# The first pair's chunk products moved into the iteration before, with all four value projections ahead of them

### Which function is being tuned?

```python
h = table[ids] @ up.T                                    # 32 sequences x 512 tokens x 192
x = layernorm(h)
Q, K, V = xpos(x @ Wq), xpos(x @ Wk), x @ Wv             # 6 heads, 128 for Q and K, 64 for V
scores = (Q @ K.T) * 128 ** -0.5 * decay_mask            # causal decay, no softmax
out = scores @ V                                         # then group norm per head, times silu(x @ Wg)
h = h + (groupnorm(out) * silu(x @ Wg)) @ Wo
h = h + ffn(layernorm(h))                                # 192 -> 768 -> 192, gelu; 6 class rows take another path
```

### What was edited?

The values of all four chunks are projected in the iteration before, between the scores of the last pair and the residual. The first pair's chunk products follow directly behind the last pair's outputs, and VectorE sums them between the channel statistics and the head moments of the last pair. As the last pair's outputs still read the old values, the new values of the last two heads are first put into a tile of their own, `v_last`, and copied over at the start of the next iteration. The first projection of the second pair's keys also moves into the iteration before, its rotary products go ahead of the second layer norm's statistics, and the group-norm moments of the last pair go ahead of its output projections.

```diff
-    jobs = [value(2), value(3), rotary(1, 0)] + turned[0] + [rotary(1, 1), sums[0]]
+    jobs = turned[0] + [rotary(1, 1)]
...
-    jobs += [states[2], rotary(0, 1, NEXT)] + scores[2] + [rotary(0, 2, NEXT), rotary(0, 3, NEXT), outs[2], gn(2)]
-    jobs += [value(0, NEXT), value(1, NEXT)]
+    jobs += [states[2], rotary(0, 1, NEXT)] + scores[2] + [value(t, NEXT) for t in range(NT)] + [rotary(0, 2, NEXT), rotary(0, 3, NEXT), outs[2], sums[0], gn(2)]
+    jobs += [rotary(1, 0, NEXT)]
...
# ScalarE
                 if t == 0 and later(i):
+                    act.wait_ge(s_o, NP * (i - 1) + 2)
+                    act.wait_ge(s_vlast, i)
+                src, last = bank_of("v_ready", t), VC - 2 * DV
+                nc.scalar.activation(v[:, t, 0:last], src[:, 0:last], ACT.Copy)
+                nc.scalar.activation(v_last[:, t, :], src[:, last:VC], ACT.Copy).then_inc(s_v, 1)
+
+            def v_last_pair(i):
+                act.wait_ge(s_v, NT * (i + 1))
+                if later(i):
                     act.wait_ge(s_o, NP * i)
-                nc.scalar.activation(v[:, t, :], bank_of("v_ready", t)[:, 0:VC], ACT.Copy).then_inc(s_v, 1)
+                nc.scalar.activation(v[:, :, VC - 2 * DV:VC], v_last[:, :, :], ACT.Copy).then_inc(s_vlast, 1)
...
+                v_last_pair(i)
                 keep_embeddings(i)
-                v_evac(i, 2)
-                v_evac(i, 3)
...
                 state_evac(i, 2)
+                if has_next:
+                    v_evac(i + 1, 0)
                 gn_apply(i, 1)
                 if has_next:
+                    for t in range(1, NT):
+                        v_evac(i + 1, t)
                     swap_halves(i + 1, 0, 0)
                     swap_halves(i + 1, 0, 1)
                 att_evac(i, 2)
-                if has_next:
-                    v_evac(i + 1, 0)
-                if has_next:
-                    v_evac(i + 1, 1)
...
# TensorE
-                project_v(i, 2)
-                project_v(i, 3)
-                project(i, 1, 0)
                 turn_keys(i, 0)
                 project(i, 1, 1)
-                key_values(i, 0)
                 scores(i, 0, 0)
...
                 scores(i, 2, 1)
+                if has_next:
+                    for t in range(NT):
+                        project_v(i + 1, t, NEXT)
                 residual(i, 0)
...
                 outputs(i, 2)
+                if has_next:
+                    key_values(i + 1, 0, NEXT)
                 if has_back:
                     second_layer(b, 3)
+                gn_moments(i, 2)
                 out_project(i, 0, (0, 1))
-                gn_moments(i, 2)
-                if has_next:
-                    project_v(i + 1, 0, NEXT)
                 out_project(i, 1, (0, 1))
+                if has_next:
+                    project(i + 1, 1, 0, NEXT)
                 residual(i, 1)
                 out_project(i, 2, (0, 1))
                 out_project(i, 3, (0, 1))
-                if has_next:
-                    project_v(i + 1, 1, NEXT)
...
# VectorE
+                rotary(i, 1, 0)
                 if has_back:
                     statistics_ln2(b)
-                rotary(i, 1, 0)
-                if has_back:
                     shift_ln2(b)
                 rotary(i, 1, 1)
-                state_sums(i, 0)
                 mask(i, 0)
...
                 channel_statistics(i, 2)
+                if has_next:
+                    state_sums(i + 1, 0)
                 head_moments(i, 2)
```

More of the change, by code:

```diff
@@ L53, in ring_jobs @@
     turned = [[("k_t_ready", 2 * p + j, 2 * NP, 0) for j in range(2)] for p in range(NP)]
-    sums = [("state_sums", 3 * p + 2, 3 * NP, 0) for p in range(NP)]
+    sums = [("state_sums", 3 * p + 2, 3 * NP, 0 if p else NEXT) for p in range(NP)]
     states = [("state_ready", p, NP, 0) for p in range(NP)]
@@ L153, in build @@
         v = sb("v", [P, NT, VC])
+        v_last = sb("v_last", [P, NT, 2 * DV])
         gate = sb("gate", [P, NP, T])
@@ L224, in build @@
         s_v = sem("v_ready")
+        s_vlast = sem("v_last_pair_ready")
         s_tanh = sem("gate_tanh")
@@ L737, in _ @@
                 swap_halves(0, 0, j)
-            v_evac(0, 0)
-            v_evac(0, 1)
+            for t in range(NT):
+                v_evac(0, t)
             act.wait_ge(s_const, N_CONST)
@@ L865, in turn_keys, with key_values @@
                     last.then_inc(s_T, 1)
-            def key_values(i, p):
+            def key_values(i, p, turn=0):
                 pe.wait_ge(s_rot, NE * NP * i + NE * p + 2)
@@ L871, in key_values @@
                     pe.wait_ge(s_v, NT * (i + 1))
-                o = take(pe, i, "state_sums", 3 * p + 2)
+                if p == 2:
+                    pe.wait_ge(s_vlast, i + 1)
+                o = take(pe, i - turn, "state_sums", 3 * p + 2)
                 for c in range(NT - 1):
@@ L1032, in body @@
                 outputs(i, 2)
+                if has_next:
+                    key_values(i + 1, 0, NEXT)
                 if has_back:
                     second_layer(b, 3)
+                gn_moments(i, 2)
                 out_project(i, 0, (0, 1))
-                gn_moments(i, 2)
+                out_project(i, 1, (0, 1))
                 if has_next:
-                    project_v(i + 1, 0, NEXT)
-                out_project(i, 1, (0, 1))
+                    project(i + 1, 1, 0, NEXT)
                 residual(i, 1)
@@ L1077, in _ @@
                 project(0, 0, e, NEXT)
-            project_v(0, 0, NEXT)
-            project_v(0, 1, NEXT)
+            for t in range(NT):
+                project_v(0, t, NEXT)
+            key_values(0, 0, NEXT)
+            project(0, 1, 0, NEXT)
             pe.wait_ge(s_const, N_CONST)
@@ L1377, in _ @@
                 rotary(0, 0, e)
+            state_sums(0, 0)
             dve.wait_ge(s_const, N_CONST)
```

### What does the profiler show before the change?

How to read it: one execution, slowest core, us unless ns; L and a number is a source line. 1 busy time by engine, 2 the same in 40 slices (tenths; PEclk the granted TensorE clock), 3 DMA queues, 4 the chain that set the end, 5 groups by cost and what they waited for, 6 DMA issues and landing times.

```text
span 1668.1 us, 38471 instructions
## 1 busy us (share of the span) xinstructions
PE 1607.0 (96%) x12676; PEld 1447.9 (87%) x12676; DVE 1360.9 (82%) x3105; ACT 883.0 (53%) x1618; POOL 736.9 (44%) x678
## 2 busy tenths in 40 slices
PE   6799999999999999999999999999999999999988
PEld 3689998888999888999988899988889998889877
DVE  2888888888888888888888888888888888888852
ACT  3455555555555555555565555556555555555533
POOL 1544445444444544444454444444444444444310
PEclk9899999999999999999999999999999999999999
DMA  8000000000000000000000000000000000000042
GB/s 224 4 5 13 12 10 8 13 8 13 13 11 11 8 13 8 13 13 10 12 8 9 12 13 13 10 13 8 8 13 13 13 10 8 13 8 13 10 131 80
DMA packets 45092, 34.40 MB, mean 21 GB/s; under 512 B 10320, under 2 KB 40976, under 8 KB 44880
## 3 DMA queue, kind: packets, MB, share of 16 engines
q1 hardware_dynamic: 40976, 29.94, 6.5%
q0 software_dynamic: 4096, 4.20, 1.4%
HBM read 21.24 MB, written 12.88 MB: 20 GB/s over the span
## 4 chain that ended last, share of the span: by engine, by line
PE 85%; DVE 8%; issue 3%; ACT 3%; DMA 1%; POOL 0%; ACTq 0%; DVEq 0%; POOLq 0%
PE resid L959 15%; PE ring L895 11%; PE resid L926 7%; PE ring L947 6%; PE ring L907 6%; PE ring L911 4%; PE ring L949 4%; PE ring L864 4%; PE ring L876 3%; PE ring L831 3%; PE ring L832 3%; PE ring L827 3%; PE ring L828 2%; PE ring L937 2%; DVE rot_c L1201 2%
## 5 line engine op out<-in xcount | busy, mean ns | idle before, releaser
L514 POOL TENSOR_TENSOR q_t<-rot_c,rot_s 128x512 f32<-128x512 f32 x192 | 245.1, 1277 | 273.6 <-DVE rot_s L1202 270.1
L514 POOL TENSOR_TENSOR kr<-rot_c,rot_s 128x512 f32<-128x512 f32 x192 | 243.9, 1277 | 229.3 <-DVE rot_s L1197 229.3
L959 PE MATMUL resid<-fc,hid 128*128 128x192 f32 x1536 | 271.1, 329 | 0.0
L959 PEld LDWEIGHTS resid<-fc,hid 128*128 128x128 f32 x1536 | 249.4, 190 | 8.1 <-issue 5.3
L674 ACT ACTIVATE hid<-ring,fc_b 128x512 f32<-128x512 f32 x192 | 132.1, 688 | 149.5 <-PE ring L949 146.0
L895 PE MATMUL ring<-q_t,k_t 128*128 128x128 f32 x1536 | 190.5, 277 | 0.0
L895 PEld LDWEIGHTS ring<-q_t,k_t 128*128 128x128 f32 x1536 | 179.3, 192 | 5.8 <-issue 5.5
L614 ACT ACTIVATE k_t<-ring 128x512 f32<-128x512 f32 x192 | 104.5, 598 | 146.8 <-PE ring L864 146.8
L947 PE MATMUL ring<-x_t,fc_hi 128*128 128x512 f32 x576 | 177.6, 417 | 1.4 <-DVE x_t L1292 1.4
L596 ACT ACTIVATE v<-ring 128x384 f32<-128x384 f32 x128 | 59.4, 490 | 189.0 <-PE ring L839 189.0
L1202 DVE TENSOR_TENSOR rot_s<-rot_s,sin_q 128x512 f32<-128x512 f32 x192 | 153.6, 800 | 0.0
(11 more groups left out here) (157 smaller groups left out, 3490.3 us busy)
## 6 DMA issues: line engine op xcount, KB each, us to landing
out<-res SPq DMA_DIRECT2D x32, 192.0 KB, 2.0
out<-res SPq DMA_DIRECT2D x32, 96.0 KB
out<-res SPq DMA_DIRECT2D x32, 91.5 KB
emb<-in_table,ids POOLq DMA_INDIRECT x128
sin_q<-in_sin_t SPq DMA_DIRECT2D x6, 256.0 KB, 7.1
sin_k<-in_sin_t SPq DMA_DIRECT2D x3, 512.0 KB, 6.8
sin_k<-in_ain_t SPq DMA_DIRECT2D x4, 384.0 KB, 5.1
sin_q<-in_ain_t SPq DMA_DIRECT2D x4, 384.0 KB, 6.7
```

The lines of the kernel that those rows point to most:

```text
L514: nc.gpsimd.tensor_tensor(o, rot_c[:, n % 3, :], rot_s[:, n % 3, :], ALU.add).then_inc(s_rot, 1)
L959: last = mm(hb[t // 2][:, (t % 2) * D:(t % 2 + 1) * D], hid[:, m, t * P:(t + 1) * P], fc2[:, m, :], start=False, stop=m == NF - 1, skip_gr ...
```

### How fast was the old version?

| What | Value |
|---|---|
| median of 3 runs | 1670.2 us |
| the profiled execution's own time | 1669.97 us |
| its span in the profile | 1668.1 us |
| TensorE matmul busy | 1607.0 us (96%) |
| VectorE busy | 1360.9 us (82%) |
| ScalarE busy | 883.0 us (53%) |
| GpSimd busy | 736.9 us (44%) |
| share of the chain that ended last: PE / DVE / ACT | 85% / 8% / 3% |

### What happened to the run time?

The kernel now needs 3.7% more time.

| Kernel | median us | lowest to highest | runs | ratio to before, 95% interval |
|---|---|---|---|---|
| before | 1669.42 | 1668.38 to 1672.67 | 4 | |
| changed | 1732.59 | 1731.17 to 1733.02 | 4 | 1.0373 [1.0355, 1.0391] |

The change makes the kernel slower by 3.7%: 63.2 us, or 2.04 us at each of the 31 handovers from one iteration to the next. The profiled execution of the changed kernel took 1732.73 us, with a span of 1730.6 us. VectorE's busy time rose from 1360.9 to 1412.0 us although it has the same 3105 instructions, so some of them got longer: that is the first hint.

A forecast was written before the change was run, and what follows sets the result against it. It took TensorE to bound the loop's second half and a VectorE and ScalarE chain the way from output projection to moments; savings less returned wait and mask stall were summed to 0.4 us, times 31 12 us: 1659 us, range 1645 to 1674.

The forecast's parts named there:

- What would come back for the power: Chain to the first pair's moments: 0.6 us come back because the layer-norm power is then waited for openly.
- a chain over VectorE and ScalarE: From the end of the output projection to the wait at the first pair's group-norm moments: claimed to bound the loop there.
- the forecast's own gain on the chain: Output projection to first pair's moments: about 2 us of VectorE work leave, 0.6 us come back.
- the part that TensorE bounds: The second half of the loop, where TensorE has almost no gaps; claimed to be bound by TensorE.
- The forecast's gain of 0.4 us per iteration: Whole steady iteration: the forecast's sum, about 0.4 us less, times 31 iterations 12 us.
- TensorE's small saving of 0.3 to 0.5 us: TensorE, per iteration: chunk products directly behind outputs (0.82 for 0.88 us) and three merged projection groups save 0.3 to 0.5 us.
- The feared stall at the mask: Last query projections wait for the last pair's masked scores: some 0.5 us; strongest counter-case 1 us, about 1679 us (slower 0.17).
- ScalarE's swaps of halves: ScalarE, in the counter-case: four value evictions delay its half swaps, with the mask stall 1 us, giving about 1679 us.
- ScalarE's wait for the first pair's outputs: ScalarE's wait of 0.57 us was to shrink because the first pair's outputs come earlier.

### Why was the prediction wrong?

The forecast was a faster kernel at 1659 us; measured were 1732.6 us against 1669.4. The main cause is a pair of collisions between VectorE and GpSimd that the change brought about: two VectorE products of every iteration, each of which reads two tensors from SBUF, are now held by a GpSimd addition that started ahead of them (1.22 us instead of 0.15, and 1.30 us instead of 0.68). The changed kernel with only GpSimd's order altered, so that both products ran beside no addition, took 1679.8 us, and the kernel before took 1668.2 us beside it: of the 63.2 us lost 11.7 us remain. By a sum, and not by a run of their own, these are TensorE work that was moved to the wrong part of the iteration.

- **What would come back for the power was mis-sized.** The forecast said that about 2 us of VectorE work leave the chain from the output projection to the group-norm moments of the first pair, and that 0.6 us come back, as VectorE must then wait openly for the layer-norm power on GpSimd. Back came 1.13 us of this wait, and 1.07 us by which the product behind it grew (the shift of the layer norm, 1.22 us against 0.15). With the rotary product early, GpSimd's addition for the first key half stood ready in the queue when the power ended; it started 0.07 us ahead of the shift and held it until its own end. ScalarE's normalisation waits for the shift, and TensorE's transposes of the normalised tile (the x2 transposes) for that, 1.52 us. With the addition put ahead of the power alone the kernel took 1700.9 us; with the rotary product alone put back between statistics and shift, 1703.9 us; with the shift alone written with one tensor input, beside the same addition, 1712.9 us.
- **A second collision was not seen at all.** Counted from the start of the x2 transposes, GpSimd's gather of the next embeddings ended after 4.44 us in the kernel before and after 5.68 us in the changed one. The addition of the first query stands behind the gather, so it now ran when VectorE's sine product of the second query was due: 1.30 us instead of 0.68. That lengthened the way from the x2 transposes to the moments from 9.54 to 10.20 us. With the first key addition already ahead of the power, moving one of the four gathers up behind the power brought 1700.9 down to 1679.8 us.
- **The path was wrong in its first half.** The forecast let a chain over VectorE and ScalarE bound the whole way from the output projection to the moments. In the kernel before, the chain that ended last ran on TensorE until 843.05 us, and over ScalarE and VectorE only from there to the moments at 848.92. Ahead of the x2 transposes ScalarE was ready 1.41 us early. VectorE work that left this stretch could therefore gain nothing by itself, and from the start of the layer-norm statistics to the normalised tile it is 5.15 us before and 5.08 us with the collisions gone. What shortened the part was the TensorE work that moved out. Without the collisions TensorE's busy time in this part fell by 1.84 us (15.53 to 13.69), but the part only by 1.37 us (16.09 to 14.72), because then TensorE waits 0.47 us ahead of the x2 transposes. That the forecast's own gain on the chain, 2 less 0.6 us, comes to 1.4 us as well is chance.
- **The sum did not charge the moved work.** The forecast named the part that TensorE bounds and then let two value projections, the key projection and the chunk products move into it at no cost. TensorE never idles there, and that part grew from 32.83 to 34.60 us, by 1.77 us. The kernel before had 1.41 us to give in the other part, so the estimate from its own rows is 0.36 us lost per iteration; with the collisions gone 0.39 us were. The forecast's gain of 0.4 us per iteration is also not the sum of its terms: 0.3 to 0.5 us on TensorE and 1.4 us on the chain, less 0.5 us of stall, make 1.2 to 1.4 us. What took it down to 0.4 us it does not say.
- **TensorE's small saving of 0.3 to 0.5 us did not come.** The moved pieces took 2.12 us at their old places (0.85 us for the value projections, 0.47 us for the key projection, 0.80 us for the chunk products), and the part that took them grew by only 1.77 us. But over the whole iteration TensorE was busy for 48.33 us before and for 48.28 us with the collisions gone, so only 0.05 us were saved.
- **The feared stall at the mask did not come.** The forecast put 0.5 us for TensorE's wait for the last pair's masked scores; its own numbers, 2.33 us from the scores to the end of the mask with 1.3 us of work between, would have given 1.0 us. Measured is no wait: four value projections and the residual take 2.15 us, the first query projection behind them starts at 802.83 us and needs only the first half of the mask, and the second starts at 803.32, where the mask ended at 803.09. ScalarE's swaps of halves for the rotary products did come later, and VectorE idles 1.34 us for them, but TensorE does not wait there.
- **ScalarE's wait for the first pair's outputs**, 0.57 us, was to shrink and did not (0.66 us; 0.67 us with the collisions gone). The outputs follow the x2 transposes on TensorE as before: from the start of these to the eviction it is 3.76 us before and 3.80 us after.

That the remaining 0.8% is the moved work is worked out as a sum (0.39 us in each of 31 iterations, 12 us, against 11.7 measured); no run moved that work back alone.

### What carries over to other kernels?

Cut an iteration at the points where the bounding engine waits, and charge moved work to the part in which it lands: it costs its full time where that engine never idles, and what it left gains only as much as the chain there has to give. How much that is can be read beforehand, as the time by which the other engines are ready early; here it was 1.41 us, and 1.77 us of work were moved. Before an operation is moved earlier, look at who consumes its result: that engine is now ready earlier too, and its next instruction may start just ahead of a short one on the critical chain and hold it. An instruction that grows from 0.15 to 1.22 us and ends with another engine's instruction is the sign to look for.

### What did the runs show of the hardware?

- A VectorE product of only four columns with two SBUF tensors was held by a GpSimd addition of 128x512 for nearly all its 1.27 us; that it was so short did not help it. Written with one tensor and a scalar per partition it ran freely (0.58 us for four).
- The kernel before has such collisions too: one of its small group-norm products takes 1.23 us at 819.24, beside a GpSimd addition from 819.19 to 820.45. It lies in the part of the iteration in which TensorE was busy for 32.80 of 32.83 us.
- When GpSimd ended the power that VectorE waited for, its own next queued addition started ahead of VectorE's product, by 0.07 us in the two cases read here (817.89 and 817.96; 808.99 and 809.06).
- GpSimd's power of 128x4 values takes 1.02 us, of one column 0.55 to 0.68 us.
